# Four 32-row tiles instead of two 64-row tiles in the mix of an attention step, with other banks and another order of the back end

**Trace summary.** One profiled execution on the slowest core, in us unless ns is written; L12 is line 12 of the kernel. 1 busy time (PEld: TensorE's weight loads), 2 busy tenths in 40 slices (PEclk: granted clock), 3 DMA queues, 4 the chain that ended last, 5 costly groups with the idle time before them and its releaser, 6 DMA issues.

```text
span 277.9 us, 8608 instructions
## 1 busy us (share of the span) xinstructions
PE 247.0 (89%) x3708; PEld 219.1 (79%) x3708; DVE 176.0 (63%) x437; ACT 90.2 (32%) x209; POOL 72.2 (26%) x124
## 2 busy tenths in 40 slices
PE   7978959999989999999999989999999978968280
PEld 4967948889889999898989878998989857746160
DVE  2236793576368766877677748775777488747634
ACT  2232530146015611562055304460346033303010
POOL 2101015142014601370128011720163027215211
PEclk9999986999999999999999999999999999999568
DMA  6999991210321042204130404031000000000000
GB/s 195 405 396 410 275 310 75 91 66 11 143 82 76 2 154 72 104 1 156 19 156 0 154 2 154 20 100 56 5 19 4 2 2 19 4 2 0 19 19 19
DMA packets 9924, 26.40 MB, mean 95 GB/s; under 512 B 1152, under 2 KB 6560, under 8 KB 7840
## 3 DMA queue, kind: packets, MB, share of 16 engines
q1 hardware_dynamic: 9888, 25.87, 26.9%
HBM read 24.82 MB, written 1.05 MB: 93 GB/s over the span
## 4 chain that ended last, share of the span: by engine, by line
PE 76%; DVE 8%; issue 6%; ACT 4%; POOL 4%; DMA 1%; DVEq 0%; POOLq 0%
PE ps_s L486 11%; PE ps_s L400 6%; PE pair1b L474 6%; PE pair1a L474 6%; PE pair0a L347 5%; PE pair1a L375 5%; PE pair0b L347 4%; PE pair0a L375 4%; PE pair1a L448 3%; PE ps_z L320 3%; PE pair0a L535 2%; PE pair1a L548 2%; PE pair1b L448 2%; PE pair0a L448 1%; PE pair0b L448 1%
## 5 line engine op out<-in xcount | busy, mean ns | idle before, releaser
L486 PE MATMUL ps_s<-wo,att 128*128 128x256 f32 x128 | 30.5, 392 | 0.0
L486 PEld LDWEIGHTS ps_s<-wo,att 128*128 128x128 f32 x128 | 24.2, 194 | 4.3 <-issue 0.3
L670 ACT ACTIVATE b_xn_hi<-ps_z 128x256 fp32r<-128x256 f32 x8 | 3.1, 384 | 73.8 <-PE ps_z L320 73.8
L1132 POOL TENSOR_TENSOR b_var<-b_mv,ln_eps 128x1 f32<-128x1 f32 x8 | 1.5, 192 | 85.8 <-DVE b_mv L896 85.8
L400 PE MATMUL ps_s<-qt,keys_t 128*32 128x64 f32 x1024 | 19.0, 229 | 3.5 <-issue 3.2
L400 PEld LDWEIGHTS ps_s<-qt,keys_t 128*32 128x32 f32 x1024 | 17.8, 151 | 4.0 <-issue 3.6
L474 PE MATMUL pair1a<-mix,wv 128*64 128x128 f32 x256 | 16.6, 280 | 3.1 <-issue 3.1
L375 PE MATMUL pair1a<-q_sb,wk 64*128 64x128 f32 x128 | 18.3, 283 | 0.3
L448 PE MATMUL pair1a<-prob_t,keys 64*128 64x128 f32 x128 | 17.5, 277 | 1.2 <-DVE prob_t L870 1.2
L375 PE MATMUL pair1b<-q_sb,wk 64*128 64x128 f32 x128 | 18.5, 285 | 0.0
L448 PE MATMUL pair0b<-prob_t,keys 64*128 64x128 f32 x128 | 18.4, 284 | 0.0
(11 more groups left out here) (170 smaller groups left out, 685.6 us busy)
## 6 DMA issues: line engine op xcount, KB each, us to landing
keys_t<-in_ctx_t SPq DMA_DIRECT2D x8, 1028.0 KB, 5.0
keys<-in_ctx_k SPq DMA_DIRECT2D x8, 1024.0 KB
wq<-in_wq SPq DMA_DIRECT2D x2, 512.0 KB, 4.7
wk<-in_wk_t SPq DMA_DIRECT2D x1, 1024.0 KB, 7.7
wv<-in_wv SPq DMA_DIRECT2D x1, 1024.0 KB, 12.5
wo<-in_wo SPq DMA_DIRECT2D x1, 1024.0 KB, 15.3
out<-x SPq DMA_DIRECT2D x8, 128.0 KB, 1.7
sw_raw<-in_swqkv_t SPq DMA_DIRECT2D x1, 768.0 KB, 11.9
```

The source lines that it names most:

```text
L486: last = mm(ps_s[:, 0:D], att[:, c, :], wo[:, c, :], start=(c == 0), stop=(c == HP - 1))
L670: return nc.scalar.activation(o, i, ACT.Copy)
L1132: g.tensor_tensor(mean, src, eps[:, 0:n], ALU.add).then_inc(s[mean_s], 1)
```

**Timings so far.**

- time, median of 3 runs: 278.13 us (276.12 to 279.79)
- the profiled execution's own time, its span: 279.88 us, 277.9 us
- TensorE (PE) busy, weight loads (PEld): 247.0 us (89%), 219.1 us (79%)
- VectorE (DVE), ScalarE (ACT), GpSimd (POOL) busy: 176.0 us (63%), 90.2 us (32%), 72.2 us (26%)
- chain that ended last, by engine: PE 76%, DVE 8%, issue 6%, ACT 4%, POOL 4%, DMA 1%
- granted PE clock, mean: 0.965 of full

**Task.**

```python
x = x + _L0_xattn_ref(_layernorm(x), ctx_1024, Wq, Wkv, Wout, bout)
    # q = x@Wq; k, v = split(context@Wkv); sim = q k^T * scale, kept where j % n_q == i
    # out = softmax(sim) @ v;  return out @ Wout + bout
x = x + _L0_attn_ref(_layernorm(x), Wqkv, ...)   # q, k normed, rotated (rope), relu; state = v^T k; res = state q; rmsnorm
x = x + _L0_ffn_ref(_layernorm(x), packed_weight, ...)  # rounded activations times ternary weights
```

**Change tried.** The mix uses 32-row matmuls on four row tiles of the array at once (`GK` = 32), each with 64 columns of probabilities instead of 128, into four banks; the two halves of D take all eight banks, so no bank is filled twice in a step. The same eight 128 x 512 copies a step remain. `prob_t` has half as many columns. The keys of a tile come in four transfers of 32 rows, without the zeroed padding that the first one waited for. The back end's product for q and k (`back_qk`) moves ahead of `back_ffn` and of the second half of the queries on PE, its bias ahead of `back_x3` and `back_x2` on DVE; the relus of ScalarE stand around the mix copies instead of between them.

```diff
-HALVES = QC // GQ
+GK = QG * MK
...
-        key9 = sb("key9", [DH, 2, D])
+        key9 = sb("key9", [TB, 2, D])
...
-        prob_w = sb("prob_w", [P, QG * MK, 2, GC])
-        prob9 = sb("prob9", [P, P])
-        prob9_t = sb("prob9_t", [DH, TB, H])
-        prob_t = sb("prob_t", [P, CH, H, GQ])
-        mix = sb("mix", [P, KD, H, CH, HALVES, GQ])
+        prob_w = sb("prob_w", [P, QG, 2, MK, GC])
+        prob9 = sb("prob9", [P, TB])
+        prob9_t = sb("prob9_t", [TB, TB, H])
+        prob_t = sb("prob_t", [P, CH, H, QG])
+        mix = sb("mix", [P, KD, H, TB, 2, GC, QG])
...
+        mix_banks = ((ps_s, ps_z, ps_y, ps_x), (pairs[0][0], pairs[1][1], pairs[1][0], pairs[0][1]))
...
             def load_keys(t):
-                sp.dma_start(keys[:, t % 2, :, :, :], a["ctx_k"][t]).then_inc(s[f"keys{t % 2}_in"], 16)
+                for g in range(GC):
+                    sp.dma_start(keys[g * GK:(g + 1) * GK, t % 2, :, :, :].rearrange("r b p d -> r (b p d)"),
+                                 a["ctx_k"][t].rearrange("(e m v q) b p d -> e v m q (b p d)", e=2, v=2, q=QG)[g // 2, g % 2])\
+                        .then_inc(s[f"keys{t % 2}_in"], 16)
                 sp.dma_start(key9[0:TB, t % 2, :], a["ctx_9"][t]).then_inc(s[f"keys{t % 2}_in"], 16)
...
-            sp.wait_ge(s["pads_set"], 4)
             load_keys(0)
...
-            def mix_job(t, j):
-
-                k, part = j // 2, j % 2
-                pair = pairs[(j + 1) % 2]
-                if j == 0:
-                    pe.wait_ge(s[f"keys{t % 2}_in"], 32 * (t // 2 + 1))
+            def mix_half(t, k):
+
+                banks = mix_banks[k]
+                if k == 0:
+                    pe.wait_ge(s[f"keys{t % 2}_in"], 16 * (GC + 1) * (t // 2 + 1))
                     pe.wait_ge(s["prob_t_set"], t + 1)
                     pe.wait_ge(s["prob9_t_set"], t + 1)
-                    if t + 1 < TILES:
-                        pe.wait_ge(s["qt_by_act"], JOBS * (t + 1) + 3)
-                        pe.wait_ge(s["qt_by_dve"], JOBS * (t + 1) + 3)
-                    else:
-                        pe.wait_ge(s["lin_t_set"], t - 1)
-                        pe.wait_ge(s["f_t_set"], t - 2)
-                        pe.wait_ge(s["x3_set"], t - 2)
-                elif j == 1:
-                    if t + 1 < TILES:
-                        pe.wait_ge(s["qt_by_act"], JOBS * (t + 2))
-                        pe.wait_ge(s["qt_by_dve"], JOBS * (t + 2))
-                    else:
-                        pe.wait_ge(s["state_set"], TB * (t - 1))
+                    pe.wait_ge(s["xn_t_set"], min(t + 3, TILES))
+                    if t >= 1:
+                        pe.wait_ge(s["qk_set"], t)
+                        pe.wait_ge(s["v_set"], t)
+                elif t + 1 < TILES:
+                    pe.wait_ge(s["qt_by_act"], JOBS * (t + 2))
+                    pe.wait_ge(s["qt_by_dve"], JOBS * (t + 2))
                 else:
-                    pe.wait_ge(s["mix_by_act"], JOBS * t + j - 1)
-                    pe.wait_ge(s["mix_by_dve"], JOBS * t + j - 1)
-                for b in range(TB):
-                    for e in range(2):
-                        rows = slice(e * DH, (e + 1) * DH)
-                        last = mm(pair[e][:, b * P:(b + 1) * P], keys[rows, t % 2, b, part, k * P:(k + 1) * P],
+                    pe.wait_ge(s["lin_t_set"], t - 1)
+                    pe.wait_ge(s["f_t_set"], t - 2)
+                    pe.wait_ge(s["x3_set"], t - 2)
+                    pe.wait_ge(s["state_set"], TB * (t - 1))
+                for c in range(CH):
+                    b, part = c // 2, c % 2
+                    for g in range(GC):
+                        rows = slice(g * GK, (g + 1) * GK)
+                        last = mm(banks[g][:, c * H * QG:(c + 1) * H * QG], keys[rows, t % 2, b, part, k * P:(k + 1) * P],
                                   prob_t[rows, part * TB + b, :, :].rearrange("p h q -> p (h q)"),
-                                  start=(b == 0), stop=(b == TB - 1), skip_group_check=True)
-                        if b == TB - 1 and e == 1:
-                            last.then_inc(s["mix_b_filled"], 1)
-                        elif b == TB - 1 and part == 1:
-                            last.then_inc(s["mix_a_filled"], 1)
-                if part == 0:
-                    mm(pair[0][:, :].rearrange("p (b h q) -> p b h q", b=TB, q=GQ)[:, :, :, 0],
-                       key9[:, t % 2, k * P:(k + 1) * P], prob9_t[:, :, :].rearrange("p b h -> p (b h)"),
-                       start=False, stop=True, skip_group_check=True).then_inc(s["mix_a_filled"], 1)
+                                  start=(c == 0), stop=(c == CH - 1), skip_group_check=True)
+                        if c == CH - 1 and g > 0:
+                            last.then_inc(s["mix_a_filled" if g == 2 else "mix_b_filled"], 1)
+                mm(banks[0][:, :].rearrange("p (b v h q) -> p b v h q", v=2, h=H, q=QG)[:, :, 0, :, 0],
+                   key9[:, t % 2, k * P:(k + 1) * P], prob9_t[:, :, :].rearrange("p b h -> p (b h)"),
+                   start=False, stop=True, skip_group_check=True).then_inc(s["mix_a_filled"], 1)
...
             def back_feat(u):
-                pe.wait_ge(s["feat_set"], 2 * u + 2)
+                pe.wait_ge(s["feat_set"], 2 * u + 1)
                 pe.wait_ge(s["xn_t_set"], min(u + 4, TILES))
+                pe.wait_ge(s["mix_by_dve"], JOBS * min(u + 1, TILES - 1) + 1)
                 pe.wait_ge(s["b_xn_lo_set"], u + 1)
                 transpose(ps_z, feat).then_inc(s["feat_t_filled"], 1)
...
                     back_out(w)
+                if u >= 0:
+                    back_qk(u)
                 if z >= 0:
                     back_ffn(z)
                 if front:
                     q_half(t + 1, 1)
                 if t + 2 < TILES:
                     transpose_xn(t + 2)
-                if u >= 0:
-                    back_qk(u)
                 transpose_prob(t)
                 if u >= 0:
                     back_v(u)
                 if front:
                     for j in range(JOBS):
                         qt_job(t + 1, j)
-                for j in range(JOBS):
-                    mix_job(t, j)
+                for k in range(KD):
+                    mix_half(t, k)
...
-            def drain_mix(t, j):
-                k, part = j // 2, j % 2
-                act.wait_ge(s["mix_a_filled"], JOBS * t + j + 1)
-                copy(mix[:, k, :, part:CH:2, 0, :].rearrange("p h b q -> p b h q"),
-                     pairs[(j + 1) % 2][0][:, :].rearrange("p (b h q) -> p b h q", b=TB, q=GQ))\
-                    .then_inc(s["mix_by_act"], 1)
+            def drain_mix(t, k):
+                for n, g in enumerate((2, 0)):
+                    act.wait_ge(s["mix_a_filled"], JOBS * t + 2 * k + n + 1)
+                    copy(mix[:, k, :, :, :, g, :].rearrange("p h b v a -> p (b v) h a"),
+                         mix_banks[k][g][:, :].rearrange("p (c h a) -> p c h a", c=CH, a=QG))\
+                        .then_inc(s["mix_by_act"], 1)
...
-                for j in range(JOBS):
-                    if u >= 0 and j >= 2:
-                        back_relu(u, j - 2)
-                    drain_mix(t, j)
+                if u >= 0:
+                    back_relu(u, 0)
+                for k in range(KD):
+                    drain_mix(t, k)
+                if u >= 0:
+                    back_relu(u, 1)
...
             def spread_prob(t):
                 dve.wait_ge(s["prob_t_filled"], t + 1)
                 V.tensor_tensor(prob_t[:, :, :, :].rearrange("p c h q -> p (c h) q"),
-                                ps_s[:, 0:P].unsqueeze(2).to_broadcast([P, CH * H, GQ]),
-                                eye8.unsqueeze(1).to_broadcast([P, CH * H, GQ]), ALU.mult).then_inc(s["prob_t_set"], 1)
-                V.tensor_copy(prob9_t[:, :, :], ps_s[0:DH, P:P + TB * H].rearrange("p (b h) -> p b h", b=TB))\
+                                ps_s[:, 0:P].unsqueeze(2).to_broadcast([P, CH * H, QG]),
+                                eye4.unsqueeze(1).to_broadcast([P, CH * H, QG]), ALU.mult).then_inc(s["prob_t_set"], 1)
...
                 softmax_prob(t)
+                if t == 1:
+                    dve.wait_ge(s["self_in"], 16 * 7)
+                    dve.wait_ge(s["rope_set"], 5)
+                if u >= 0:
+                    back_bias_qk(u)
                 if z >= 0:
                     back_x3(z)
                 if w >= 0:
                     back_x2(w)
-                if t == 1:
-                    dve.wait_ge(s["self_in"], 16 * 7)
-                    dve.wait_ge(s["rope_set"], 5)
-                if u >= 0:
-                    back_bias_qk(u)
```

More of the change, by code:

```diff
@@ L46 @@
 C_KV = C_ID + P
-C_EYE8 = C_KV + KVW
-C_EYE4 = C_EYE8 + GQ
+C_EYE4 = C_KV + KVW
 C_ABSENT = C_EYE4 + QG
@@ L64, in constants @@
     c[:, C_KV + P:C_KV + KVW] = p[:, None] // SD == np.arange(HH)[None, :]
-    c[:, C_EYE8:C_EYE8 + GQ] = p[:, None] % GQ == np.arange(GQ)[None, :]
```

(35 more changed lines are left out.)

**After the run.** Run time went up by 4.7%.

The changed kernel takes 291.67 us (median of 4 runs, 290.91 to 292.34) against 278.96 us for the kernel before beside it: 1.047 times the time (95% interval 1.041 to 1.054). It is slower, outside the predicted range and on the other side. Medians and ranges in this document are of all executions, while the ratios leave out the few that ran in a slower state, so they can differ a little from the quotient of two medians.

The account below looks back on a forecast made before the run. It took TensorE to bound the middle steps, from first mix to first value matmul. Gains of 4.5 + 1.6 + 0.6 + 0.75 = 7.4 us off 278.1 gave 271 us, between 265.5 and 276.5.

Parts of the forecast that it names:

- The work of the array halves, so a turn of four takes 0.09 us.: Mix of each step: 32 turns of four 64-column matmuls at 0.09 us, 2.9 us, plus 0.3 for the ninth keys.
- the 0.75 us a step that was to be won: Middle steps: first mix matmul to first value matmul falls from 4.75 to about 4.0 us, 4.5 us over six steps.
- the way to no gain: Mix: at 0.11 us a turn, the wait for the copies eats the rest and no gain comes at all.
- The values wait for a copy behind the end of the mix.: Between mix and values: values wait for a VectorE copy of 0.69 us, making the stretch about 4.0 us.
- The ffn's wait of 1.6 us goes, the last step's wait of 1.2 us halves.: The q and k product fills the ffn's input wait, 1.6 us; the last step's probability-spreading wait halves with its columns, 0.6 us.
- a gain of 0.6 + 0.75 us: Last step: 0.6 us from the halved wait for the spread probabilities, and 0.75 us from the mix.
- In the first step the values wait 3.1 us for their weights.: First step: values wait 3.1 us for weights from memory, so nothing is won there.
- its slow case: Narrow weight loads not side by side: 0.18 us a turn, mix 5.8 us, 1.9 us more a step, about 290 us; slower 0.05.

**Why the prediction was wrong.**

**The main cause.** The change made TensorE run dry in the last step, and its clock fell from 2.4 to 1.2 GHz for 10 us, over the whole mix and the values. With 16 idle matmuls (nobody reads their results) put into that gap and all else left as changed, the last step took 25.1 us instead of 29.6 (24.4 before), and the kernel 285.75 us, 1.021 times the kernel before, instead of 1.047: 0.027 of the 0.047, shown by a run. The gap comes from two parts of the change. The new mix fills the bank in which `v` is made, so it cannot start before VectorE has read `v`, which in the middle steps is hidden behind the query products and in the last step is not: with the four-way mix alone the wait was 1.3 us, the clock fell, and the kernel took 1.034 times as long. And the new order puts a sum of VectorE ahead of `prob_t` and `v` beside a product of GpSimd (the rotation of q and k), where it takes 1.33 us instead of 0.47; the wait becomes 2.2 us. The new order with the old mix cost nothing in sum (1.003).

**"The work of the array halves, so a turn of four takes 0.09 us."** This step of the sum failed. A turn takes 0.11 us, as long as a turn of two 64-row tiles with 128 columns did. With weights of 64 columns instead of 128, and as many matmuls and streamed columns, it took 0.06 us, and a middle step 27.3 us instead of 28.7: the weight loads set the pace, and the change did not touch their width. (The result rows halved with the weights, but the four-way state product puts more than twice as many results into a bank in 0.11 us.) The Trainium skill, "TensorE: Matmul & The Clock Gate", section "LDWEIGHTS (loading the stationary operand)", says that a load costs by its columns, not by its rows, and gives columns / 1.2 in ns; an estimate from this is 107 ns for 128 and 53 ns for 64, and the trace agrees with 0.11 and 0.06 us at a granted clock of 2.4 GHz. So 32 turns cost 0.7 us a step more than forecast, nearly the 0.75 us a step that was to be won. The prediction named 0.11 us as the way to no gain and had in its rows a four-way product with weights as wide that showed 0.11 us. It took a value between this and the 0.074 us of the scores, whose weights are only 32 columns wide.

**"The values wait for a copy behind the end of the mix."** This held: 0.30 us in six steps. From mix to values it took 4.90 us, 4.0 us forecast, 4.75 us before; 0.7 of the 0.9 us is the turn. A middle step took 28.7 us, 28.6 before, but that is two effects in one: the four-way mix in the old order took 29.0 us, the old mix in the new order 28.35, so the mix cost some 0.4 us a step and the order hid 0.3 of it.

**"The ffn's wait of 1.6 us goes, the last step's wait of 1.2 us halves."** The first fell to 1.0 us. The second did go, as `prob_t` took 0.68 instead of 1.21 us, but the sum stopped at the tile that was waited for: behind it in VectorE's order stands `v`, and the mix now needs it. Where the sum had a gain of 0.6 + 0.75 us, the last step lost 5.2 us.

**"In the first step the values wait 3.1 us for their weights."** Misread. That wait stands in the middle of the value matmuls, after 25 had started, and no releaser is shown for it; it ends 1.5 us after a block of instructions came in. The new kernel has its longest such wait, 2.97 us, in the scores, and lost 2.6 us in the first step. With the old transfer, fills and wait at the start, the changed kernel took 1.034 times the kernel before instead of 1.047, and its first output product began at 45.7 us (45.2 before, 48.3 as changed), but at up to 48.4 us in profiles of other kernels with the same start and mix. When idle matmuls also stood in the last step, the old start took no more off.

**What the sum left out.** It counted waits at their length and took the clock as given. On a kernel in which TensorE is nearly always busy, a wait of 2 us cost 5 us. The prediction's figure for its slow case, 290 us, is near the measured 291.67 us by luck: it rested on turns of 0.18 us, and they took 0.11.

**What stays open.** About 2% over the kernel before remained with the last step repaired, and 1.027 (1.019 to 1.035) with the clock also kept in every middle step and the old start. In that profile an undisturbed middle step is only 0.1 us longer than before; of the 7.0 us more, 2.4 lie in the first step, 1.9 in the next six, 1.2 in the last and 1.4 behind it. Waits without a releaser are 3.2 us longer (11.3 against 8.1 us in all), and in the longest, 4.3 us in the first step's mix, the clock fell to 1.2 GHz for 10 us; in the kernel before it fell for 6.8 us in the wait of 3.1 us. The program has 512 more matmul instructions, with their loads, and four or five more 16 KB blocks of instructions (33 or 34 for 29). All 38 waits of 0.7 us or more without a releaser, in nine profiles and outside the state's product, end 1.2 to 1.6 us after one has come in. That points to fetching instructions, but no run took this cost away, so the cause of the last 2% is not shown.

**What to carry to other kernels.**

Before cutting matmuls into smaller row tiles, compare the columns that stream with the columns of the weights: where the turn is already as long as the weight load (here 0.11 us for 128 float32 columns), fewer columns a turn win nothing. Ask of every buffer that a reordered stage takes over who reads it last in the first and last step, where the work that hides the wait in the middle is missing. And price a new gap on TensorE by what the clock does behind it, not by its length; a few idle matmuls in the gap tell it apart in one run.

**What the runs showed of the hardware.**

- The clock of TensorE fell after short gaps: in the last step with the four-way mix to 1.2 GHz for 10 us after 2.2 us of idle time, and for about as long after 1.3 us; in three of five profiles in one middle step for about 3.4 us behind a wait of 0.30 us, which left it at 2.4 GHz in the other steps. With the two-way mix it fell for some 3.4 us after 2.0 us of idle time (the new order alone), and 1.2 us in the kernel before left it at 2.4 GHz. At 1.2 GHz a turn of four takes 0.21 us instead of 0.11, so the weight loads slow down with the matmuls.
- A sum of VectorE with two tensors from SBUF took nearly three times as long behind the start of a product of GpSimd. From the timeline of the changed kernel's last step, first VectorE, then GpSimd:

```profile
236.10 1.33 DVE L968 SCALAR_TENSOR_TENSOR x<-y_g,y_rinv,x 128x256 f32<-128x256 f32 x1
...
235.87 1.28 POOL L1150 TENSOR_TENSOR feat<-qk,rope_a 128x512 f32<-128x512 f32 x1 [1.16 <-DVE qk L911]
```

  It ends 0.3 us after GpSimd's product, and so it went in five steps; in the kernel before, where GpSimd began later, the same sum took 0.47 us. In one step of the changed kernel VectorE began first, and GpSimd paid, with 1.46 us:

```profile
90.17 0.47 DVE L968 SCALAR_TENSOR_TENSOR x<-y_g,y_rinv,x 128x256 f32<-128x256 f32 x1
90.33 1.46 POOL L1150 TENSOR_TENSOR feat<-qk,rope_a 128x512 f32<-128x512 f32 x1 [1.16 <-DVE qk L911]
```

  The Trainium skill, "SBUF — State Buffer", section "SBUF: two separate sides", says of the port pair that VectorE and GpSimd share that whoever starts first has it for the whole instruction, also against a VectorE operation with two SBUF inputs where GpSimd reads SBUF; the trace agrees, with 1.33 and 0.47 us.
- Thirty-two-row tiles do run four at a time, with starts some 0.01 us apart across the banks; only the rate on each bank did not rise.
- TensorE's instructions came in blocks of 16 KB, one for some 256 matmuls and weight loads, and 38 waits of 0.8 to 4.3 us, in the middle of a run of matmuls and with no releaser shown, each end 1.2 to 1.6 us after such a block. Most blocks, some 290 in nine profiles, brought no such wait.
